# Moving key and value projections of a later attention between the stages of a two-layer block

**Profile.** One profiled execution on the slowest core, in us unless ns is written; L12 is line 12 of the kernel. 1 busy time (PEld: TensorE's weight loads), 2 busy tenths in 40 slices (PEclk: granted clock), 3 DMA queues, 4 the chain that ended last, 5 costly groups with the idle time before them and its releaser, 6 DMA issues. The chain is left out here.

```text
span 1734.7 us, 41166 instructions
## 1 busy us (share of the span) xinstructions
PE 1579.9 (91%) x16490; PEld 1206.3 (70%) x16490; DVE 1215.9 (70%) x2401; ACT 788.9 (45%) x1856; POOL 611.3 (35%) x525
## 2 busy tenths in 40 slices
PE   6888989999998989999999788999989789999998
PEld 3444467545576679999998555666668678589897
DVE  4577778981077468888882447777679678578787
ACT  1222742121043444444443337788738623566664
POOL 1340200000020066666654305686548644103110
PEclk8997999999999999999999899999999889999999
DMA  9992049601032585655645845455300000001001
GB/s 289 316 322 87 1 162 213 133 31 44 0 128 74 164 285 192 222 198 191 224 159 151 241 137 186 152 162 163 111 25 1 15 22 10 13 4 41 25 7 49
DMA packets 143212, 214.84 MB, mean 124 GB/s; under 512 B 38128, under 2 KB 116528, under 8 KB 137136
## 3 DMA queue, kind: packets, MB, share of 16 engines
q1 hardware_dynamic: 106848, 104.06, 20.9%
q0 software_dynamic: 10368, 58.47, 10.1%
q10 hardware_dynamic: 25808, 49.68, 9.0%
HBM read 164.91 MB, written 47.25 MB: 122 GB/s over the span
## 5 line engine op out<-in xcount | busy, mean ns | idle before, releaser
L2045 DVE TENSOR_TENSOR f_hL<-f_hr,f_hH 128x512 fp32r<-128x512 f32 x92 | 140.9, 1587 | 43.0 <-ACT f_hH L1902 43.0
L321 PE MATMUL ps<-kv_ctx,kv_w 128*128 128x257 f32 x512 | 133.2, 395 | 20.3 <-PEq L1743 9.7
L2193 POOL TENSOR_TENSOR a_pr<-a_pr,a_inv 128x1028 f32<-128x1028 f32 x64 | 121.6, 1900 | 72.9 <-DVE a_inv L2319 72.6
L325 PE MATMUL ps<-kv_w,kv_ctx 128*128 128x256 f32 x512 | 126.5, 391 | 13.5 <-ACT kv_kv L345 13.5
L111 PE MATMUL ps<-f_xTH,f_w1H 128*128 128x256 f32 x368 | 106.5, 289 | 18.0 <-issue 15.7
L321 PEld LDWEIGHTS ps<-kv_ctx,kv_w 128*128 128x128 f32 x512 | 94.2, 196 | 40.9 <-issue 17.7
L325 PEld LDWEIGHTS ps<-kv_w,kv_ctx 128*128 128x128 f32 x512 | 96.0, 194 | 35.2 <-ACT kv_kv L345 21.8
L2287 ACT ACTIVATE a_pr<-ps,a_neg 128x257 f32<-128x257 f32 x256 | 117.7, 477 | 0.1
L1556 POOL TENSOR_TENSOR b0m_pm<-b_dr,b_gates 128x256 f32<-128x256 f32 x16 | 13.2, 830 | 286.8 <-SPq L1520 257.8
L3164 DVE SCALAR_TENSOR_TENSOR x<-ps,g_gate,x 128x256 f32<-128x256 f32 x256 | 105.2, 477 | 0.0
L112 PE MATMUL ps<-f_xTL,f_w1H 128*128 128x256 f32 x368 | 104.7, 284 | 0.0
(11 more groups left out here) (420 smaller groups left out, 4536.2 us busy)
## 6 DMA issues: line engine op xcount, KB each, us to landing
a_kv<-kv SPq DMA_DIRECT2D x64, 513.0 KB, 3.5
kv<-kv_kv ACTq DMA_DIRECT2D x53, 513.0 KB, 5.6
a_ctxT<-in_ctxT SPq DMA_DIRECT2D x32, 514.0 KB, 7.9
a_ctxR<-in_ctx SPq DMA_DIRECT2D x32, 512.0 KB
kv_ctx<-in_ctxT ACTq DMA_DIRECT2D x61, 257.0 KB, 3.3
outs<-f_yo SPq DMA_DIRECT2D x23, 256.0 KB, 2.4
kv<-f_kv ACTq DMA_DIRECT2D x5, 513.0 KB, 9.2
gw_raw<-in_L_ffn_upT SPq DMA_DIRECT2D x20, 128.0 KB, 2.1
```

What stands on the lines that cost most here:

```text
L321: done = e.matmul(out[:, 0:NK], self.w[:, 0, c, cols(part)], ctx[:, c, :], start=(c == 0), stop=(c == DC - 1))
L325: done = e.matmul(out[:, cols(t, D)], ctx[:, c, cols(t)], self.w[:, 1, c, :], start=(c == 0), stop=(c == DC - 1))
L2045: e.tensor_tensor(h[1][:, j % 2, 2 * q:2 * q + 2, :], hr[:, q, :, :], h[0][:, j % 2, 2 * q:2 * q + 2, :].bitcast(F32), ALU.subtract).then_ ...
L2193: e.tensor_tensor(pr[:, b % 3, :, :], pr[:, b % 3, :, :], inv[:, b % 2, :].unsqueeze(2).to_broadcast([P, HG, NK]), ALU.mult).then_inc(*p_p ...
```

**Timings so far.**

| | us |
|---|---|
| time, median of 3 (lowest, highest) | 1736.75 (1732.46, 1738.82) |
| time of the profiled execution | 1736.75 |
| its span in the profile | 1734.7 |
| TensorE matmul busy | 1579.9 (91%) |
| TensorE weight load busy | 1206.3 (70%) |
| VectorE busy | 1215.9 (70%) |
| ScalarE busy | 788.9 (45%) |
| GpSimd busy | 611.3 (35%) |

**Computes.**

```python
x = x + xattn0(layernorm(x), ctx)
x = x + delta_attention(layernorm(x))
x = x + experts0(layernorm(x))      # 8 experts, top 2
# L1_xattn: B = 64 batches, 257 context rows, D = 256
k = (ctx @ Wk.T + bk)               # per batch: 257 x 256
v = (ctx @ Wv.T + bv)
x = x + attention(layernorm(x) @ Wq.T, k, v) @ Wo.T + bo
x = x + self_attention(layernorm(x))
x = x + experts1(layernorm(x))
```

**Modification.** The 64 batches are dealt out otherwise. Host stages before: cross_attention_0 2, delta attention 2 + 30, the routing of experts_0 11, the end of experts_0 12, the queries of cross_attention_1 7. After: 2, 29, 9, 12, 12. In parts, the first stage of the delta attention (b0a) goes from 6 parts near its end to 1 at its start; the mix from 28 to 24; the routing with the first expert block from 33 to 27 (4 of these behind the first `hidden`); the query stage, with 4 parts in the loop behind it, from 21 to 36. At the end of experts_0 the root of the next norm stands 6 evictions ahead of the last instead of 2. In the routing GpSimd casts the first expert's weights after the first gather of rows and the second gather of weights instead of before.

```diff
--- before.py
+++ after.py
@@ -30,7 +30,7 @@
 KV = 2 * NK + 2 * D
-AHEAD = (2, 2, 30, 11, 12, 7)
+AHEAD = (2, 29, 9, 12, 12)
 class Sig:
@@ -948,8 +948,7 @@
         ld_b, ld_f, ld_2 = Y.sigs_of("dma", "beta fir rest")
         a_first = Y.sig("act", "first0")
         A = K.keys
-        A.host(AHEAD[1], (0, 1), A.own)
-        A.host(AHEAD[2], (6, 7), A.own)
+        A.host(AHEAD[1], (6, 7), A.own)
         with Layer(K, "b0a") as Z:
             cv = Z.sb("cv", [P, 6, 512])
@@ -1033,6 +1032,8 @@
                             done = e.transpose(K.ps[:, 6, cols(j)], norm[:, g % 2, cols(j)], K.ident[:, :])
                         done.then_inc(*t_nb.up())
+                    A.pe(e, 1)
+                    A.wait_taken(e)
                     for t in range(4):
                         turn(t)
                     e.wait_ge(*ld_1.at(64))
@@ -1045,16 +1046,10 @@
                     norms(1)
                     project(3)
                     norms_back(0)
-
-                    e.wait_ge(*v_tap.at(conv_tap(3, 1, TAPS - 1)))
-                    A.pe(e, 1)
                     norms_back(1)
                     norms(2)
-                    A.pe(e, 2)
                     norms_back(2)
-                    A.pe(e, 2)
                     norms(3)
-                    A.pe(e, 1)
                     norms_back(3)
                 @block.gpsimd
@@ -1093,6 +1088,7 @@
                         e.wait_ge(*v_tap.at(conv_tap(g, n, TAPS - 1)))
                         e.activation(dst[:, cols(g, 512)], cv[:, n, :], ACT.Silu).then_inc(*a_silu.up())
+                    A.act(e, 1)
                     for t in range(4):
                         turned(t)
                     e.wait_ge(*ld_1.at(64))
@@ -1113,8 +1109,6 @@
                             e.activation(braw[:, :], K.ps[:, 6, :], ACT.Copy).then_inc(*a_b.up())
                         if p in (6, 9, 12):
                             normed(p // 3 - 2)
-                        if p >= len(pairs) - 1:
-                            A.act(e, 2)
                         if p:
                             g, n = pairs[p - 1]
                             silu(g, n)
@@ -1124,11 +1118,9 @@
                             first_tap(e, F, fir, 0, p - 5).then_inc(*a_first.up())
                     e.wait_ge(*v_b.at(1))
                     e.activation(beta[:, :, :], beta[:, :, :], ACT.Sigmoid).then_inc(*a_sig.up())
-                    A.act(e, 1)
-                    normed(3)
-                    A.act(e, 1)
                     e.wait_ge(*v_n.at(NG - 1))
                     e.activation(rn[:, 0:12, :], rn[:, 0:12, :], ACT.Sqrt).then_inc(*a_root.up())
+                    normed(3)
                     e.wait_ge(*v_n.at(NG))
                     e.activation(rn[:, 12:16, :], rn[:, 12:16, :], ACT.Sqrt).then_inc(*a_root.up())
@@ -1528,7 +1520,6 @@
                         done = e.transpose(K.ps[:, 2 * s + c // 4, cols(c % 4)], F[:, c, cols(t)], K.ident[:, :])
                     done.then_inc(*t_T.up())
                     ahead.pe(e, 2 if t % 2 or t == 0 else 1)
-                ahead.pe(e, 3)
                 ahead.wait_taken(e)
                 for t in range(NT + 1):
                     if t < NT:
@@ -1563,10 +1554,8 @@
                         e.wait_ge(*v_ss.at(t - 1))
                     e.activation(sq[:, t % 2, :], dr[:, t, :], ACT.Square).then_inc(*a_sq.up())
                     ahead.act(e, 2 if t % 2 or t == 0 else 1)
-                ahead.act(e, 1)
                 e.wait_ge(*v_eps.at(1))
                 e.activation(ss[:, :, :], ss[:, :, :], ACT.Sqrt).then_inc(*a_root.up())
-                ahead.act(e, 2)
                 for t in range(NT):
                     s = t % 2
                     e.wait_ge(*t_oT.at(t + 1))
@@ -1665,7 +1654,7 @@
 def experts_0(K):
     I = K.ins
     E, FC, H = E0, FC0, BLOCK // P
-    WIDE, RING, TAIL = FC0 * D, 4, 2
+    WIDE, RING, TAIL = FC0 * D, 4, 6
     with Layer(K, "f0") as Y:
         sb = Y.sb
         kv1 = KvPlace(Y, sb("kv1", [P, KV])[:, :], "kv1")
@@ -1697,7 +1686,7 @@
             passed = Z.sb("passed", [P, BLOCKS, E])
             row_f = Z.sb("rowf", [P, BLOCKS])
             A = K.keys
-            A.host(AHEAD[3], (6, 7), A.own + [kv1])
+            A.host(AHEAD[2], (6, 7), A.own + [kv1])
             T = NormTranspose(Z, rows=xr, logits=(wr, E, rl[:, :, :]))
             R = PairRanks(Z, "e", rl[:, :, :], rank[:, :, :])
             a_exp = Z.sig("act", "exp")
@@ -1733,8 +1722,8 @@
         kv2, kv3 = (KvPlace(Y, at, f"kv{n + 2}") for n, at in enumerate(
             places(place1[:, 0:2 * KV].rearrange("p (s n) -> p s n", s=2))))
-        A.host(AHEAD[4], (0, 1, 2, 3), A.own + [kv2, kv3, kv1])
-        assert AHEAD[4] % 5 == 2
+        A.host(AHEAD[3], (0, 1, 2, 3), A.own + [kv2, kv3, kv1])
+        assert AHEAD[3] % 5 == 2
         yg = place2[:, 0:2 * RING * D].rearrange("p (t k n) -> p t k n", k=2, n=D)
         def flat(t, j):
@@ -1776,12 +1765,12 @@
                 e.wait_ge(*v_row.at(3))
                 gather1(0)
-                high1(0)
                 e.wait_ge(*st_r.at(16 * NT))
                 e.wait_ge(*v_token.at(1))
                 gather_rows(0)
+                gather1(1)
+                high1(0)
                 gather_rows(1)
-                gather1(1)
                 e.wait_ge(*v_gates.at(1))
                 gather2(0)
                 for j in range(BLOCKS):
@@ -1844,8 +1833,6 @@
                     s = j % 2
                     e.wait_ge(*v_w2.at(j + 1))
                     e.wait_ge(*v_l.at(4 * j + 4))
-                    if j == 0:
-                        A.wait_taken(e)
                     if j >= 2:
                         e.wait_ge(*a_y.at(j - 1))
                     for n in range(H):
@@ -1874,18 +1861,17 @@
                     done = e.matmul(K.ps[:, 1, 0:CHUNKS], at_lane[:, n, :], named[:, n, :],
                                     start=(n == 0), stop=(n == 2 * NT - 1))
                 done.then_inc(*t_named.up())
-                A.pe(e, 3 * AHEAD[3] - 26)
+                A.pe(e, 3 * AHEAD[2] - 22)
                 turn(0)
                 hidden(0)
                 turn(1)
-                A.pe(e, 4)
                 for j in range(1, BLOCKS + 1):
                     if j + 1 < BLOCKS:
                         turn(j + 1)
                     if j < BLOCKS:
                         hidden(j)
                     outputs(j - 1)
-                A.pe(e, 3 * AHEAD[4])
+                A.pe(e, 3 * AHEAD[3])
             @block.scalar
             def _(e):
@@ -1905,7 +1891,7 @@
                 T.act(e, lambda t: A.act(e, (t + 1) % 2))
                 e.wait_ge(*v_sub.at(1))
                 e.activation(rl[:, :, :], rl[:, :, :], ACT.Exp).then_inc(*a_exp.up())
-                A.act(e, 3 * AHEAD[3] - 14)
+                A.act(e, 3 * AHEAD[2] - 10)
                 e.wait_ge(*v_gates.at(1))
                 turned(0)
                 for j in range(BLOCKS + 1):
@@ -1922,7 +1908,6 @@
                         high(j, 3)
                         if j == 0:
                             turned(1)
-                            A.act(e, 4)
                     else:
                         e.wait_ge(*v_w1.at(BLOCKS))
                     if j:
@@ -1931,7 +1916,7 @@
                         if u >= 2:
                             e.wait_ge(*st_y[u % 2].at(16 * (u // 2)))
                         e.activation(yo[:, u % 2, :, :], K.ps[:, 6 + u % 2, :].rearrange("p (n d) -> p n d", n=H), ACT.Copy).then_inc(*a_y.up())
-                A.act(e, 3 * AHEAD[4] - TAIL)
+                A.act(e, 3 * AHEAD[3] - TAIL)
                 K.norms["a1"].act(e)
                 A.act(e, TAIL)
                 for place in (kv1, kv2, kv3):
@@ -2092,9 +2077,7 @@
             cl = Z.sb("cl", [P, DC, B])
             vlm = Z.sb("vlm", [B, HG, D])
             A = K.keys
-            A.host(AHEAD[5], (6, 7), A.own + [kv1])
-            beside = 3 * AHEAD[5] - 2 - RAMP
-            assert beside <= NT
+            A.host(AHEAD[4], (6, 7), A.own + [kv1])
             ld, d_vl = Z.sigs_of("dma", "w vl")
             T = NormTranspose(Z, xnT)
@@ -2128,7 +2111,7 @@
                 @block.tensor
                 def _(e):
                     A.pe(e, 2)
-                    T.pe(e, lambda t: A.pe(e, int(t < beside)))
+                    T.pe(e, lambda t: A.pe(e, 1))
                     e.wait_ge(*ld.at(112))
                     for c in range(DC):
                         done = e.matmul(K.ps[0:B, 4, 0:D], cl[:, c, :], wv[:, c, :], start=(c == 0), stop=(c == DC - 1))
@@ -2138,13 +2121,15 @@
                                         start=(c == 0), stop=(c == DC - 1))
                     done.then_inc(*t_vl.up())
                     e.wait_ge(*T.ev.at(NT))
+                    A.pe(e, 3 * AHEAD[4] - 18 - RAMP)
                     A.wait_taken(e)
                     Q.pe(e)
                 @block.scalar
                 def _(e):
                     A.act(e, 2)
```

(3 more changed lines are left out.)

**Forecast.** The prediction took the parts added ahead of the query matmuls, where nothing else runs, to lie wholly on the path: 19 - 2.2 - 1.7 - 3 + 1 = +13.1 us, so 1750 us, within 1742 to 1758.

**After the run.** New time over old: 1.0147, so slower.

| | before | after |
|---|---|---|
| time, median of 3, us | 1736.75 | 1763.99 (1760.20 to 1766.49) |
| ratio to before (95% interval) | | 1.0147 (1.0115 to 1.0178) |
| time of the profiled execution, us | 1736.75 | 1770.57 |
| span in the profile, us | 1734.7 | 1768.5 |
| mean granted TensorE clock | 0.961 | 0.952 |

The change made the kernel slower by 27 us (the interval says 20 to 31), outside the predicted range. The profiled execution of after is 6.6 us above its median, so the two traces lie 33.8 us apart. 4.0 of these come behind the changed stages: from the query matmuls to the last update of x, where both kernels issue the same work, it took 720.4 us against 716.4.

The account below looks back on a forecast made before the run.

Parts of the forecast that it names:

- 15 parts of key and value work more: Query stage of cross_attention_1: 15 x 1.19 = 17.9 us plus about 1 us for unlanded stores, 19 us, all on the path.
- the savings in the other stages: Delta attention and routing: parts taken away and the later cast were to save 2.2, 1.7 and 3 us.
- First stage of the delta attention: End of b0a: five parts fewer shorten VectorE's 7.92 us idle by about 3.5; one early part returns 1.3: -2.2 us.
- The mix: delta_mix: the root came 3.04 us late; two evictions less ahead of it give -1.7 us.
- The routing: Routing: GpSimd's 1.88 us cast no longer delays the first row gathers, for which TensorE waited 1.70 us: -3 us.
- the four parts behind the first expert block: Behind hidden(0): they give nothing, since hidden(1) starts only after VectorE's low half at 636.43.
- the tail of experts_0: End of experts_0: two parts (about 2.4 us) left behind the root, two batches' transfers off the gathers: together +1 us.

**Why the prediction was wrong in its size.**

The prediction said slower, by 13 us; it is slower by 27. **The main cause of the measured time** was named and nearly sized: 15 parts of key and value work more (a part is a third of a batch) in the query stage of cross_attention_1, 14 of them ahead of the query matmuls, where the other engines have next to nothing to do. The prediction had 19 us for them. The query stage grew from 29.7 to 50.3 us (+20.6), 17.2 of it between two small products and the query matmuls. Adding those parts alone to the old kernel cost 20.4 us (ratio 1.0117, 1.0074 to 1.0159) with the same 17.2 us at the same place, and taking them out of the new kernel left 1.0017 of the old time, where it was 1.0147 with them. So 20 of the 27 us are shown from both sides. TensorE is in order there: the trace has the query matmuls directly behind the last part, after 0.56 us for its eviction. The Trainium skill, PSUM — Partial Sum Buffer, section Engine vs sequencer instructions, says the same of TensorE, that matmuls start and complete in program order. By that, work whose result isn't needed yet still delays what stands behind it.

**The step that failed: the savings in the other stages.** The prediction subtracted 6.9 us for the parts taken out of the delta attention and the routing and for the later cast of weights. With all of these edits kept, the five moved batches left out and the short tail put back, the kernel took 1741.75 us against 1741.16 (ratio 1.0000, 0.9974 to 1.0026): a saving of 4.5 us at most, and most likely none. One by one, in the six traces (the kernels before and after and four that keep part of the change; three have the old dealing in these stages and three the new):

- First stage of the delta attention, predicted -2.2 us. The part at its start cost 2.3 us instead of 1.3 (first normalised row to first convolution tap: 7.5 us in the mean of the three kernels without it, 9.8 in the three with it). The rest of the stage, without the five parts and their evictions near its end, is 3.8 us shorter (68.2 against 64.4). That makes -1.5, near the prediction. The next stage gave it back and more: from the end of the first to the outputs of the first half it took 114.4, 113.4 and 115.1 us in the three kernels with the old dealing there (the old kernel and two runs built on it) and 118.0, 117.5 and 117.8 in the three with the new. 54 parts stand ahead of those outputs in either. The prediction took the earlier end of one stage for an earlier end of the next, without asking what the next is bound by.

In all six kernels it is TensorE: VectorE has done its share and waits for those outputs. ScalarE's evictions in turn wait for stores, here from 230 to 350 us (engine, line, releaser: us in all, times, longest), first before, then after:

```profile
ACT kv_kv L345 <- DMA kv<-kv_kv: 14.0, 7, 3.1
```

```profile
ACT kv_kv L345 <- DMA kv<-kv_kv: 17.9, 10, 2.7
```

The evictions wait for the stores that free their places, 7 times before and 10 after. VectorE came 5.4 us sooner to the end of the first half's triangular steps (329.7 against 335.1 us), of which 4.7 were the earlier start of the stage, and then waited 7.54 us for TensorE's outputs instead of 3.26:

```profile
349.93 0.87 DVE L1424 TENSOR_TENSOR b_dr<-ps,b_rn 128x256 f32<-128x256 f32 x2 [3.26 <-PE ps L1281]
```

```profile
348.79 0.87 DVE L1416 TENSOR_TENSOR b_dr<-ps,b_rn 128x256 f32<-128x256 f32 x2 [7.54 <-PE ps L1273]
```

The other four kernels agree. In the three with the old dealing the waits for stores are 11.4 to 14.0 us and TensorE's matmuls wait 5.5 to 6.5 us for evictions, up to the first of these outputs; in the three with the new they are 14.5 to 17.9 and 7.4 to 9.9 us. In the mean TensorE waits 2.4 us more, of the 3.5 us that the stage took longer. That the stores' pace is what holds the parts back is read from these waits; no run isolates it from the parts' other order, and what makes up the remaining microsecond stays open.

- The mix (the stage that ends the delta attention), predicted -1.7 us. The reciprocal did come 1.3 us sooner after the sum of squares (2.0 us against 3.3). But TensorE now stands idle in front of the second half:

```profile
536.56 1.09 PE L1531 MATMUL ps<-ident,xnb 128*128 128x128 f32 x4 [5.31 <-DVE xnb L1595]
537.78 2.08 PE L1539 MATMUL ps<-b_wo,b0m_xs 128*128 128x256 f32 x4
```

After 5.31 idle us the matmuls run at the lower level: 2.08 us for a group that takes 1.03 in the steady part, the 1.2 and 2.4 GHz levels, and the granted clock of 530 to 562 us is 0.89, where it was 1.00. The same 5.31 us and 0.89 stand in the other two kernels with the new dealing. From the sum of squares to the next stage it is 28.8 to 28.9 us in the three kernels with the old dealing and 29.0 to 29.2 in the three with the new. The parts that were removed had kept TensorE busy, and with it the clock up. By the Trainium skill, TensorE: Matmul & The Clock Gate, section What's actually happening, the array falls to 1.2 GHz when idle; the trace agrees with those two durations.

- The routing, predicted -3 us, though the wait that it named was 1.70 us. The token list came 1.7 us later, as its matmuls took 5.67 us against 4.38 (but 5.57 in the kernel with the longer tail alone, whose routing is the old one), and the five parts ahead of the transposes ended only at 620.3 us. TensorE was no longer waiting for the gathers. ScalarE then copied the transposes 1.1 us later than before, behind the last part's eviction and a store that took 1.20 us to issue. From the first normalised row to the first expert matmul it is 60.3, 63.8 and 61.5 us in the three kernels with the old order and 61.5, 61.6 and 61.5 in the three with the new. That the four parts behind the first expert block give nothing was right: 20.2 us to the first output matmul before, 20.1 after.

**The other step that failed: the tail of experts_0**, where the root of the next norm stands six evictions ahead of the last instead of two, predicted +1 us. From the reciprocal behind the root to the next stage it took 1.75 us before and 6.6 after, and 7.2 with the longer tail as the only edit, where the whole kernel took +4.0 us (ratio 1.0023, 1.0002 to 1.0043; +1 lies inside this interval, and it is the trace that shows the miss). The prediction charged two parts at full pace (2.4 us) and paid for them with faster gathers. They ran mostly at the lower level of the clock after 7 to 10 us without work (granted 0.60 after, 0.54 with the tail as the only edit), 4.7 us from the start of the first to the end of the second (5.3 with the tail as the only edit), and then came an eviction, the issue of a store and the change of stages; the gathers gained 1.2 us at most. What came back was something else: with the long tail TensorE had the full clock when the next stage started (granted 1.00, where it was 0.56 with the short one), and VectorE's second step there came 2.2 us after its first instead of 3.7.

The sum by these terms: 20.6 for the query stage (with what came back in it), 4.9 at the change of stages, 0 for the savings, 25.5 us against 27.2 measured, whose interval is 20 to 31. The two traces differ by more, 33.8 us: besides these 25.5, the last gathers of experts_0 took 2.4 us longer, the routing and the expert blocks 1.9 together, and the stages behind the query matmuls 4.0. No run ties these to the change: over the six kernels the gathers vary from 54.8 to 58.4 us, the routing with the expert blocks from 362.8 to 367.1 (the longest in a kernel that leaves them as they were), and the rest from 715.9 to 720.4.

**What to carry to other kernels.**

Filler work has a price at the place where it goes and a refund at the place where it came from, and the two are read from different rows: the price is its whole duration wherever nothing else runs, the refund is only what the stages behind it don't take back. Follow a saved microsecond to the end of the next stage before counting it, and look whether the filler had kept TensorE's clock up. An engine that waits in front of a late value holds up every eviction behind it, and TensorE behind them; here the two parts placed behind such a wait were paid at the lower clock.

**What the runs showed that was not expected.**

- Two parts behind an idle TensorE took 4.3 to 5.3 us in three kernels, where the same two take 2.8 us when it has been busy.
- The transposes of the query stage with one part each took 27.6 to 32.6 us in six kernels, with 15 parts (27.7, 27.6, 28.9, 31.3) and with 16 (31.1, 32.6). ScalarE's waits for stores there were 3.8 to 4.4 us in the three shortest and 5.4 to 7.3 in the three longest, so the landing of stores seems to move the stage by more than the one part does.
- In the delta attention VectorE was done 5.4 us sooner, and the outputs that it waits for came only 1.1 us sooner (348.1 against 349.2).
